# Attention over 8192 keys: the last sums of a head nine scores later, and another order of work in the last head

**Profiler page.** The page is one execution under the profiler, slowest core; times in us unless marked ns, Lnnn a source line. Parts: engine busy times, 40 slices in busy tenths (PEclk is TensorE's granted clock), DMA queues, the critical chain, the costliest instruction groups (busy, mean ns, idle before and its releaser), DMA issues. The chain is left out here.

```text
span 1432.5 us, 19442 instructions
## 1 busy us (share of the span) xinstructions
PE 1371.4 (96%) x7220; PEld 905.3 (63%) x7220; DVE 867.3 (61%) x1358; ACT 705.9 (49%) x1280; POOL 801.1 (56%) x267
## 2 busy tenths in 40 slices
PE   7999999999999999999999999999999986989999
PEld 6678888888755555555555555555555532777777
DVE  5333434343478777877888787788777503456552
ACT  4222222222257666766676676666666764431310
POOL 4000000000049998999999899999999964411441
PEclk9999999999999999999999999999999998999999
DMA  8386675757458898898989888989899554310120
GB/s 266 109 257 192 192 214 177 236 167 232 159 136 200 188 208 182 191 212 188 201 191 213 184 199 193 202 192 210 201 197 195 122 118 152 98 51 1 51 67 30
DMA packets 110562, 242.59 MB, mean 169 GB/s; under 512 B 18001, under 2 KB 51025, under 8 KB 95122
## 3 DMA queue, kind: packets, MB, share of 16 engines
q1 hardware_dynamic: 99250, 159.74, 38.1%
q0 software_dynamic: 11232, 81.79, 29.5%
HBM read 99.39 MB, written 53.61 MB: 107 GB/s over the span
## 5 line engine op out<-in xcount | busy, mean ns | idle before, releaser
L778 POOL TENSOR_TENSOR pool_sum<-prob,pool_sum 128x2048 f32<-128x2048 f32 x139 | 656.9, 4726 | 426.1 <-PE out_ps L692 399.6
L743 DVE TENSOR_REDUCE parts<-pass 128x1 f32<-128x512 f32 x952 | 580.8, 683 | 147.7 <-PE pass L664 146.2
L814 ACT ACTIVATE prob<-score 128x512 f32<-128x512 f32 x868 | 443.3, 620 | 159.5 <-PE score L679 159.4
L679 PE MATMUL score<-qs,keys 97*128 97x512 f32 x993 | 405.4, 411 | 2.7 <-PEq L85 2.5
L664 PE MATMUL pass<-keys,qs 96*128 96x512 f32 x952 | 380.1, 399 | 0.0
L679 PEld LDWEIGHTS score<-qs,keys 97*128 97x128 f32 x993 | 188.0, 190 | 149.5 <-issue 91.4
L692 PE MATMUL out_ps<-prob,vh 128*32 128x512 f32 x1792 | 212.1, 597 | 3.7 <-ACT prob L814 3.7
L664 PEld LDWEIGHTS pass<-keys,qs 96*128 96x128 f32 x952 | 182.0, 191 | 37.1 <-issue 6.9
L244 ACT ACTIVATE khi<-proj,bk_sb 128x512 fp32r<-128x512 f32 x64 | 44.1, 690 | 218.4 <-PE proj L394 218.4
L309 DVE SCALAR_TENSOR_TENSOR klo<-proj,bk_sb,khi 128x512 fp32r<-128x512 f32 x64 | 47.8, 750 | 119.3 <-ACT khi L244 119.3
L692 PEld LDWEIGHTS out_ps<-prob,vh 128*32 128x32 f32 x1792 | 48.4, 109 | 110.0 <-issue 80.7
(11 more groups left out here) (210 smaller groups left out, 1356.3 us busy)
## 6 DMA issues: line engine op xcount, KB each, us to landing
dma_sum<-prob POOLq DMA_DIRECT2D x78, 1024.0 KB, 9.1
keys<-keys_high SPq DMA_DIRECT2D x112, 256.0 KB, 7.0
keys_high<-khi SPq DMA_DIRECT2D x16, 1024.0 KB, 4.4
keys_low<-klo SPq DMA_DIRECT2D x16, 1024.0 KB, 7.8
values<-o_part SPq DMA_DIRECT2D x16, 1024.0 KB, 8.7
vh<-values SPq DMA_DIRECT2D x32, 512.0 KB, 7.1
o_part<-in_ctxT SPq DMA_DIRECT2D x15, 1024.0 KB, 10.7
keys<-keys_low SPq DMA_DIRECT2D x56, 256.0 KB, 5.9
```

Of the source, the lines that this page charges most:

```text
L679: pe.matmul(score_bank(h, k)[:, :], keys[0:KM, u, k * P:(k + 1) * P], qs[0:KM, h % 3, :], start=True, stop=True).then_inc(score_ready, 1)
L743: dve.tensor_reduce(parts[:, n % C, n // C:n // C + 1], pass1[n % UNIT_BANKS][:, :], AX.X, ALU.max).then_inc(part_done, 1)
L778: pool.tensor_tensor(total, four(h, q), total, ALU.add).then_inc(pool_added, 1)
L814: act.activation(one(h, k), score_bank(h, k)[:, :], ACT.Exp, scale=1.0 / math.sqrt(HD)).then_inc(exp_done, 1)
```

**Timings so far.**

| | before |
|---|---|
| time, median of 3 runs | 1438.15 us (1432.34 to 1441.03) |
| time of the profiled execution | 1434.2 us |
| span of its profile | 1432.5 us |
| TensorE (PE) busy | 1371.4 us, 96% |
| VectorE (DVE) busy | 867.3 us, 61% |
| GpSimd (POOL) busy | 801.1 us, 56% |
| ScalarE (ACT) busy | 705.9 us, 49% |

**Task.**

```python
q = query @ Wq + bq                      # 512 x 512, from layernorm(x)
k = key @ Wk + bk;  v = value @ Wv + bv  # 8192 x 512, from the context
scores = einsum('bhqd,bhkd->bhqk', q, k) / sqrt(32)
attn = softmax(scores, axis=-1)
out = einsum('bhqk,bhkd->bhqd', attn, v)
```

**Change tried.**

`DEN_AT` goes from 21 to 30, in all heads but the last. The last head gets its own table: values of two quads after scores 13, 21, 29, 37, 45, 53 and 61, the values of the previous head's last two quads at step 5 instead of 3, and the previous head's last sums at step 29. Of the last head's owners two differ: quad 10 goes from TensorE (P) to GpSimd (B), quad 12 from TensorE (P) to a DMA (D). The PSUM bank of the last sums follows `DEN_AT` by a formula that stays (`DEN_UNIT`).

```diff
-DEN_AT = 21
+DEN_AT = 30
+LAST_BURSTS = {13: (0, 1), 21: (2, 3), 29: (4, 5), 37: (6, 7), 45: (8, 9), 53: (10, 11), 61: (12, 13)}
+LAST_TAIL_AT, LAST_DEN_AT = 5, 29
...
-LAST_OWNER = "DBBDBBDBPDPPPPPP"
+LAST_OWNER = "DBBDBBDBPDBPDPPP"
...
+        def tail_at(h):
+
+            return LAST_TAIL_AT if h == H - 1 else TAIL_AT
+
+        def den_at(h):
+
+            return LAST_DEN_AT if h == H - 1 else DEN_AT
...
-                    if k == TAIL_AT and h:
+                    if k == tail_at(h) and h:
                         values(h - 1, TAIL)
-                    if k in BURSTS:
+                    if h < H - 1 and k in BURSTS:
                         values(h, BURSTS[k])
-                    if k == DEN_AT and h:
+                    if k == den_at(h) and h:
                         denominators(h - 1)
+                    if h == H - 1 and k in LAST_BURSTS:
+                        values(h, LAST_BURSTS[k])
...
-                    if k == TAIL_AT + 1 and h:
+                    if k == tail_at(h) + 1 and h:
                         values_out(h - 1)
                     exponential(h, k)
-                    if k == DEN_AT and h:
+                    if k == den_at(h) and h:
                         denominators_out(h - 1)
```

**After the run.**

| | before | after |
|---|---|---|
| time, median | 1439.59 us (1432.34 to 1444.15) | 1521.12 us (1520.26 to 1526.27) |
| span of the profile | 1432.5 us | 1519.5 us |
| TensorE busy | 1371.4 us | 1399.3 us |
| granted TensorE clock, mean | 0.986 | 0.952 |

A forecast was written before the change was run, and what follows sets the result against it. TensorE, stalled before the last sums, and GpSimd were taken to set the pace together. Gains of 13 us in the heads, 3.6 from the last head's stall and 2 net made 18.6 us: 1438 to about 1420 us, range 1409 to 1433.

The forecast's parts named there:

- Moved nine scores later: Last sums of the previous head, from step 21: moved some 6 us later, they find the DMA accumulation already landed.
- 13 us in the heads: All heads but the last: 13 of TensorE's 17.8 us of stall ahead of the last sums reach the period.
- 5.6 us in the last head: Last head: 3.6 us from its stall going, plus 2 us net from smaller bursts and two quads' sums leaving TensorE.
- the forecast 18.6 us: Whole kernel: the total gain, 13 + 3.6 + 2 us, taking 1438 to about 1420 us.
- 21.4 us of true stall: TensorE ahead of the last sums: 25.6 us of waits less ordinary gaps; 3.6 in the last head, 17.8 in others.
- the stall in the last head: TensorE's wait at 1153.47 us for a DMA accumulation ahead of the last sums: it goes, giving 3.6 us.
- two quads' sums: Last head: the sums of two quads leave TensorE, about 2 x 0.5 us, within the 2 us net.
- The way to the other side: GpSimd and its accumulations are the true pace, some 4 us added, 1442 us; slower by over 1% had chance 0.05.
- the same stall returns at step 30: Last sums at their new place: TensorE waits for the accumulation there again; part of the 1442 us case.
- quad 12's accumulation lands after the last scores: End of the last head: this accumulation comes late, adding some 4 us; part of the 1442 us case.

**Why the prediction was wrong.**

**What happened.** The main cause is the order of the DMA queue of SyncE, the engine that issues the loads. The store of a head's denominators waits for the last sums and stands ahead of the loads for a later head, so the later sums held those loads back. They bunched, the DMA engines stayed full, and the row of maxima that the next head's first score needs came late: each of its four transfers of 0.5 KB took 7.3 us to land instead of 2.4 us (medians). TensorE then stood still for 71.5 us in 13 heads, and ran at a lower clock after each stop (0.56 of it granted in one such stretch), so that it was busy 33.6 us more than in the kernel after with the store moved behind two loads. Holding back the store alone, in the kernel before and with no other change, gave 1523.34 us; the kernel with the store so moved took 1415.47 us instead of 1521.12 us.

**The step that failed.** The prediction moved the last sums nine scores later and asked only what they wait for: "Moved nine scores later (some 6 us with a burst), the last sums find the accumulation landed." That half was right for all heads but the last: the wait ahead of the sums fell from 25.6 to 6.8 us. It did not ask who waits for them, and its sum has no term for that, where the runs showed 71.5 us of waiting for the row and 33.6 us of more busy time, for the most part from the lower clock. TensorE's matmul, ScalarE's copy, SyncE's store and the loads behind that store are one chain, and the trace of before showed it: SyncE's store at 1010.74 us and the first load at 1011.37 us.

**The sum, without that cost.** 13 us in the heads and 5.6 us in the last head were forecast. In the kernel after with the store moved behind two loads, the interval between two heads' maxima was 47.99 us instead of 49.19 us over 14 heads, 16.8 us in all, and the last head took 53.8 us from its maxima to its last sums instead of 57.1 us, 3.3 us less. The rest of the kernel took 1.6 us more, so the forecast 18.6 us stand against 18.5 us in span (1432.5 to 1414.0) and 25.3 us in medians (1440.79 to 1415.47), a ratio of 0.9848. That the total comes so close in span is luck: the two terms are off by 3.8 and 2.3 us in opposite directions, and neither came about as it was worked out. The forecast took 21.4 us of true stall from the waits of the weight loader, which runs ahead of the matmuls; the matmuls themselves waited 13.7 us in 12 times from 470 us on, 3.0 of them in the last head. So the heads gained more than these stalls, and no run here splits up the rest. And the stall in the last head, which was to go and give 3.6 us, stayed: 2.87 us instead of 3.02 us in that run. Other rows of the last head fell: TensorE waited 0.9 us for exponentials instead of 3.7 us, and two quads' sums left it, about 0.9 us each (24 matmuls for three quads take 2.76 us in the trace of before) where 0.5 us were assumed.

**The way to the other side.** As the strongest way to a slower kernel the prediction named two things, for 1442 us together, and gave a chance of 0.05 to slower by over 1%. That the same stall returns at step 30 did not come about. That quad 12's accumulation lands after the last scores did: TensorE waited 3.7 us for it at 1275.30, about the 4 us named. The way that the time really took, through the DMA queue, was not among them, and the range of 1409 to 1433 us missed by 88 us.

**What the last head gave.** With its new order alone the kernel took 1436.21 us, ratio 0.998 (0.9953 to 1.0007): 3.6 us by the trace, and no difference that these timings can show.

**What to carry to other kernels.**

Before an operation is moved later, follow what it releases as well as what it waits for, down to the queues that issue in order: a store in a DMA queue holds back every load written behind it. Give such a store a place behind the loads that don't need it, and time it anew, since the place may also have been keeping loads off another transfer: here the store moved alone cost 3.9%, the later sums without it cost 5.9%, and both together, with the last head's new order, gained 1.5%. A small transfer on the critical path came late here while the DMA engines were full, by either queue, so leave them room just ahead of it.

**What the runs showed of the hardware.**

- A transfer of 0.5 KB took 7.3 us to land (median) when it was issued 7 to 17 us behind some 3 MB of loads (13 transfers of 64 to 512 KB), with an accumulation of 1 MB under way as well; it took 2.4 us where those loads had landed. Sending it by ScalarE's queue, which carried nothing else, instead of SyncE's left it at 7.3 us.
- A stop of TensorE of some 5 us cost nearly half as much again after it: the same 7204 matmuls were busy for 33.6 us more in the kernel with 71.5 us of such stops than in the one with 0.4 us. In the 5 us after one of them 0.56 of the clock was granted, mostly the lower of its two levels (1.2 GHz).
- An accumulating DMA of 1 MB, the last of a head, took 8.9 to 12.8 us from issue to use in 13 heads with loads of queries and the first keys issued beside it, 7.4 and 7.0 us in the two heads of the same run without such loads, and 7.0 to 8.2 us where these came only after it.
